# Lookups of 512 samples at once, and the rounded table blocks multiplied ahead of the rests

### What is the reference?

```python
e = jnp.stack([tbl_0[ids[:, 0]], ..., tbl_25[ids[:, 25]]], axis=1)
combined = jnp.concatenate([dense_output[:, None, :], e], axis=1)      # 2048 x 27 x 128
interactions = jnp.einsum('bfd,bgd->bfg', combined, combined)
iu, ju = jnp.triu_indices(27, k=1)
z = jnp.concatenate([dense_output, interactions[:, iu, ju]], axis=1)
h = jnp.concatenate([z, dense_output], axis=1)                          # 2048 x 607
h = jnp.maximum(h @ W_top1 + b_top1, 0.0)                               # 512
h = jnp.maximum(h @ W_top2 + b_top2, 0.0)                               # 256
y = h @ W_top3                                                          # 1
```

### Which lines change?

- Tables are divided in two sets. After the first pairs, each lookup serves 512 samples (two pairs) of one table: the lookups of one step are five tables of the one set for pairs (s, s+1), those of the next step four tables of the other set. Matmuls then have 512 columns in place of 256. The lookups of pair 0 have 256 columns, and so have five of pair 1 and the four of the last step.
- `features` holds two pairs in one 32-slot pitch, shifted by five slots.
- A one-hot buffer keeps its size. A lookup of 512 samples is cut in chunks of 3 to 5 blocks, each chunk one buffer, made and released by itself.
- Within a chunk all `table_hi` blocks are multiplied first, then all `table_lo` blocks. In pair 0 the first need only the rounded table, and the second wait part by part (4 blocks) for the split.
- The pairs that take an eleventh-field lookup in place of a gather are 3 and 4 (before: 1 and 2).
- SyncE's index loads become rings of five places of 512 columns; indices are laid out by the host in the order of the loads and of the samples in `features`.
- The loop over pairs is written out on all engines.

```diff
-EXTRA_PAIRS = (1, 2)
+EXTRA_PAIRS = (3, 4)
...
+EVEN_FIRST, ODD_FIRST = (4, 5, 6, 7, 8), (0, 1, 2, 3)
+SHIFT = 5
...
+LOOKUPS = (
+    [(k, (0,)) for k in range(K1H)],
+    [(k, (1,)) for k in EVEN_FIRST] + [(k, (2, 1)) for k in ODD_FIRST],
+    [(k, (2, 3)) for k in EVEN_FIRST],
+    [(k, (4, 3)) for k in ODD_FIRST] + [(K1H, (4, 3))],
+    [(k, (4, 5)) for k in EVEN_FIRST],
+    [(k, (6, 5)) for k in ODD_FIRST],
+    [(k, (6, 7)) for k in EVEN_FIRST],
+    [(k, (7,)) for k in ODD_FIRST],
+)
...
+def plan_chunks():
+
+    chunks = []
+    for s, made in enumerate(LOOKUPS):
+        for i, (k, pairs) in enumerate(made):
+            begin = 0
+            while begin < KTS[k]:
+                room = [SLOT_BLOCKS[(len(chunks) + n) % ONEHOT_SLOTS] // len(pairs) for n in range(ONEHOT_SLOTS)]
+                left = KTS[k] - begin
+                count = next(n for n in range(1, 2 * ONEHOT_SLOTS) if sum((room * 2)[:n]) >= left)
+                size = min(room[0], -(-left // count))
+                chunks.append((s, i, begin, begin + size))
+                begin += size
+    return chunks
...
 # VectorE
-            def make_onehot(s, k, first):
...
+            def make_onehot(c):
+                s, i, begin, end = CHUNKS[c]
+                k, pairs = LOOKUPS[s][i]
+                width, blocks_made = PAIR * len(pairs), end - begin
+                load, col, end_col = ids_at(s, i)
+                dve.wait_ge(ids_loaded[load % ID_PLACES], 16 * (load // ID_PLACES + 1))
+                if c >= ONEHOT_SLOTS:
+                    dve.wait_ge(chunk_multiplied, c - ONEHOT_SLOTS + 1)
                 dve.tensor_tensor(
...
+                    onehot[c % ONEHOT_SLOTS][0:KROWS, 0:blocks_made * width].rearrange("p (t c) -> p t c", c=width),
+                    ids[0:KROWS, col:end_col].unsqueeze(1).broadcast_to([KROWS, blocks_made, width]),
+                    numbers(KTS[k])[:, begin:end].unsqueeze(2).broadcast_to([KROWS, blocks_made, width]),
                     ALU.is_equal).then_inc(onehot_made, 1)
...
-            for k in range(EARLY):
-                make_onehot(1, k, False)
...
+            make_onehot(chunks_of_pair(1)[0])
...
 # TensorE
-            def look_up(s, k, first):
-                pe.wait_ge(onehot_made, lookups_before(s) + k + 1)
-                if first:
-                    pe.wait_ge(table_split, parts_split(k))
...
-                for kt in range(KTS[k]):
-                    for part, table in enumerate((table_hi[k], table_lo[k])):
-                        last_mm = pe.matmul(lookup_bank(k)[:, 0:PAIR], table[0:KROWS, kt, :],
-                                            onehot[k % ONEHOT_SLOTS][0:KROWS, kt, :],
-                                            start=kt + part == 0, stop=kt + part == KTS[k])
-                last_mm.then_inc(lookup_done, 1)
+            def look_up(s, i):
+                k, pairs = LOOKUPS[s][i]
+                sums = lookup_sums(s, i)
+                if s == 0:
+                    pe.wait_ge(table_hi_ready, k + 1)
...
+                for c in chunks_of(s, i):
+                    _, _, begin, end = CHUNKS[c]
+                    pe.wait_ge(onehot_made, c + 1)
+                    for kt in range(begin, end):
+                        pe.matmul(sums, table_hi[k][0:KROWS, kt, :], onehot_block(c, kt), start=kt == 0, stop=False)
+                    for kt in range(begin, end):
+                        if s == 0:
+
+                            pe.wait_ge(table_split, next(n for n, _, part_end in parts_of(k) if kt < part_end) + 1)
+                        last_mm = pe.matmul(sums, table_lo[k][0:KROWS, kt, :], onehot_block(c, kt),
+                                            start=False, stop=kt + 1 == KTS[k])
+                    last_mm.then_inc(chunk_multiplied, 1)
```

More of the change, by code:

```diff
@@ L51 @@
 ONEHOT_SLOTS = 3
-ID_PARTS = ((0, 1), (1, 3), (3, 6), (6, 10))
+SLOT_BLOCKS = KTS[0:ONEHOT_SLOTS]
+EVEN_FIRST, ODD_FIRST = (4, 5, 6, 7, 8), (0, 1, 2, 3)
+SHIFT = 5
+EXTRA_AT = len(ODD_FIRST)
+DENSE_AT = EXTRA_AT + 1
+GATHERED_AT = DENSE_AT + 1
+EVEN_FIRST_AT = GATHERED_AT + NGATHER - 1
+TABLE_AT = {k: n for n, k in enumerate(ODD_FIRST)} | {k: EVEN_FIRST_AT + n for n, k in enumerate(EVEN_FIRST)} | {
+    K1H: EXTRA_AT}
 EARLY = 2
@@ L82, in is_extra @@
 def is_extra(s):
-    return s in EXTRA_PAIRS if isinstance(s, int) else False
+    return s in EXTRA_PAIRS
 def extras_before(s):
-    return sum(p < s for p in EXTRA_PAIRS) if isinstance(s, int) else len(EXTRA_PAIRS)
+    return sum(p < s for p in EXTRA_PAIRS)
+LOOKUPS = (
[8 more added lines that the diff above has]
+)
@@ L90, in lookups @@
 def lookups(s):
-    return K1H + is_extra(s)
+    return len(LOOKUPS[s])
 def lookups_before(s):
-    return K1H * s + extras_before(s)
+    return sum(lookups(p) for p in range(s))
+def plan_chunks():
[11 more added lines that the diff above has]
+    return chunks
@@ new lines, with chunks_of, chunks_of_pair, plan_ids @@
+CHUNKS = plan_chunks()
+def chunks_of(s, i):
+    return [c for c, chunk in enumerate(CHUNKS) if chunk[0:2] == (s, i)]
+def chunks_of_pair(s):
+    return [c for c, chunk in enumerate(CHUNKS) if chunk[0] == s]
+def plan_ids():
+    loads = [(0, 0, 1)]
+    for s, made in enumerate(LOOKUPS):
+        i = 1 if s == 0 else 0
+        while i < len(made):
+            both = i + 1 < len(made) and len(made[i][1]) + len(made[i + 1][1]) == 2
+            loads.append((s, i, i + 1 + both))
+            i += 1 + both
+    return loads
@@ new lines, with load_width, ids_at, groups_after @@
+ID_LOADS = plan_ids()
+ID_PLACES = 5
+EARLY_LOADS = 2
+ID_COLS = 2 * PAIR
+def load_width(n):
+    s, begin, end = ID_LOADS[n]
+    return sum(PAIR * len(LOOKUPS[s][i][1]) for i in range(begin, end))
+def ids_at(s, i):
+    n = next(n for n, (of, begin, end) in enumerate(ID_LOADS) if of == s and begin <= i < end)
+    begin = ID_COLS * (n % ID_PLACES) + PAIR * (i - ID_LOADS[n][1])
+    return n, begin, begin + PAIR * len(LOOKUPS[s][i][1])
+def groups_after(s, i):
+    late = groups(s) - lookups(s)
+    return range(max(i + late, 0) if i else 0, max(i + late + 1, 0))
@@ L98, in groups, with first_slot @@
+def first_slot(s):
+    return SHIFT * (s % 2)
 def groups(s):
@@ L133, in build @@
         table_hi = [sbuf(f"table_hi{k}", [128, KTS[k], D], f32r) for k in range(NTABLES)]
-        onehot = [sbuf(f"onehot{i}", [128, KTS[i], PAIR], f32r) for i in range(ONEHOT_SLOTS)]
-        ids = sbuf("ids", [128, NTABLES * PAIR], i16)
+        onehot = [sbuf(f"onehot{i}", [128, SLOT_BLOCKS[i] * PAIR], f32r) for i in range(ONEHOT_SLOTS)]
+        ids = sbuf("ids", [128, ID_PLACES * ID_COLS], i16)
         row_idx = sbuf("row_idx", [128, sum(KT_OF)], i32)
@@ L193, in staged_hi, with lookup_sums, in_gram_bank, onehot_block @@
             return t_bank[bank_of[n] - 2][0:KROWS, 0:kt, :]
-        def lookup_bank(k):
-            return x_bank[k % 2] if k < K1H else g_bank[0]
+        def lookup_sums(s, i):
+            if (s, i) == (1, EARLY):
+                return t_bank[TBANKS - 1][:, 0:PAIR // TILE, :].rearrange("d f p -> d (f p)")
+            bank = g_bank[0] if in_gram_bank(s, i) else x_bank[i % 2]
+            return bank[:, 0:PAIR * len(LOOKUPS[s][i][1])]
+        def in_gram_bank(s, i):
+            return i == lookups(s) - 1 and lookups(s) % 2 == 0
+        def onehot_block(c, kt):
+            s, i, begin, end = CHUNKS[c]
+            width = PAIR * len(LOOKUPS[s][i][1])
+            return onehot[c % ONEHOT_SLOTS][0:KROWS, width * (kt - begin):width * (kt - begin + 1)]
         def transpose_banks(s, u):
-            return TBANKS - 1 if isinstance(s, int) and s == 0 and u == 0 else TBANKS
+            return TBANKS - 1 if s == 0 and u == 0 else TBANKS
         def numbers(kt):
@@ L206, in build @@
         gathered = [[sem(f"gathered{u}_{g}") for g in range(NGRP)] for u in range(2)]
-        ids_loaded = [sem(f"ids_loaded{i}") for i in range(len(ID_PARTS))]
+        ids_loaded = [sem(f"ids_loaded{i}") for i in range(ID_PLACES)]
         row_idx_made = sem("row_idx_made")
@@ L244, in build @@
         block = ctx.enter_context(nc.Block())
[L246 to L252, removed]
         def bank_blocks(u, i, j):
@@ L271, in _, with load_ids, load_ids_of @@
         def _(sp):
[L272 to L283, removed]
+            def load_ids(n):
+                if n >= ID_PLACES:
+                    s, _, end = ID_LOADS[n - ID_PLACES]
+                    sp.wait_ge(onehot_made, chunks_of(s, end - 1)[-1] + 1)
+                begin = sum(load_width(m) for m in range(n))
+                place, width = ID_COLS * (n % ID_PLACES), load_width(n)
+                sp.dma_start(ids[:, place:place + width], ids_onehot[0:1, begin:begin + width].broadcast_to([128, width])
+                             ).then_inc(ids_loaded[n % ID_PLACES], 16)
+            def load_ids_of(s, some=slice(None)):
+                for n in [n for n, load in enumerate(ID_LOADS) if load[0] == s][some]:
+                    load_ids(n)
```

(136 more changed lines are left out.)

28 lines of the change are left out of this document (13 added, 15 removed).

### Where does the old version spend its time?

How to read it: one execution, slowest core, us unless ns; L and a number is a source line. 1 busy time by engine, 2 the same in 40 slices (tenths; PEclk the granted TensorE clock), 3 DMA queues, 4 the chain that set the end, 5 groups by cost and what they waited for, 6 DMA issues and landing times.

```text
span 365.1 us, 9935 instructions
## 1 busy us (share of the span) xinstructions
PE 347.9 (95%) x4090; PEld 323.7 (89%) x4090; DVE 247.2 (68%) x245; ACT 185.7 (51%) x383; POOL 256.5 (70%) x278
## 2 busy tenths in 40 slices
PE   6977788999999999999999999999999999999997
PEld 5876788998899988998899988998899988998886
DVE  6999978939589294956669294956669294963130
ACT  2898547355534545444644545444643545444553
POOL 5777777777777777777777777777777777777020
PEclk9999999999999999999999999999999999999999
DMA  6992733342142312432233411432133311312110
GB/s 189 371 337 77 252 102 91 89 124 59 52 121 59 126 52 61 123 101 75 59 92 85 128 53 50 125 94 83 50 92 87 122 56 52 108 53 59 41 25 2
DMA packets 21222, 36.28 MB, mean 99 GB/s; under 512 B 6712, under 2 KB 13322, under 8 KB 21194
## 3 DMA queue, kind: packets, MB, share of 16 engines
q0 software_dynamic: 8704, 17.62, 16.9%
q1 hardware_dynamic: 12490, 18.26, 15.9%
HBM read 32.71 MB, written 0.01 MB: 90 GB/s over the span
## 4 chain that ended last, share of the span: by engine, by line
PE 83%; DVE 9%; DMA 3%; issue 2%; ACT 1%; SPq 1%; DVEq 0%
PE x_bank L640 35%; PE g_bank L682 15%; PE x_bank L713 11%; PE t_bank L656 8%; PE x_bank L728 7%; DVE onehot L433 6%; PE x_bank L701 4%; DMA table_raw<-tbl 3%; DVE table_lo L421 3%; PE g_bank L640 1%; PE t_bank L728 1%; PE x_bank L734 1%; DVE blocks L447 1%; PE g_bank L713 1%; SPq L274 0%
## 5 line engine op out<-in xcount | busy, mean ns | idle before, releaser
L393 POOL DMA_INDIRECT rows<-tbl,index x268 | 253.7, 947 | 83.0 <-issue 78.9
L433 DVE TENSOR_TENSOR onehot<-ids,row_number 128x2048 fp32r<-128x2048 int16 (+1 forms) x74 | 178.7, 2469 | 18.8 <-PE x_bank L640 16.9
L640 PE MATMUL x_bank<-onehot,table_hi 128*128 128x256 f32 x624 | 154.9, 289 | 8.3 <-issue 4.4
L640 PE MATMUL x_bank<-onehot,table_lo 128*128 128x256 f32 x624 | 151.3, 283 | 0.0
L640 PEld LDWEIGHTS x_bank<-onehot,table_hi 128*128 128x128 f32 x624 | 119.4, 191 | 13.0 <-issue 12.1
L640 PEld LDWEIGHTS x_bank<-onehot,table_lo 128*128 128x128 f32 x624 | 119.7, 192 | 0.0
L565 ACT ACTIVATE features<-x_bank 128x256 f32<-128x256 f32 x72 | 45.7, 635 | 84.9 <-PE x_bank L640 84.0
L447 DVE COPY blocks<-g_bank 26x208 f32<-26x208 f32 x128 | 46.6, 364 | 56.2 <-PE g_bank L682 52.0
L682 PEld LDWEIGHTS g_bank<-features 128*58 128x58 f32 x2048 | 57.6, 133 | 9.3 <-issue 4.3
L682 PE MATMUL g_bank<-features 128*58 128x52 f32 x2048 | 61.3, 217 | 2.6 <-ACT features L517 1.5
L529 ACT ACTIVATE blocks<-g_bank 26x208 f32<-26x208 f32 x128 | 43.2, 338 | 24.1 <-PE g_bank L682 22.1
(11 more groups left out here) (45 smaller groups left out, 125.5 us busy)
## 6 DMA issues: line engine op xcount, KB each, us to landing
rows<-tbl,index POOLq DMA_INDIRECT x268, 2.5
table_raw<-tbl SPq DMA_DIRECT2D x6, 512.0 KB, 12.6
table_raw<-tbl SPq DMA_DIRECT2D x4, 640.0 KB, 12.7
ids<-ids_onehot SPq DMA_DIRECT2D x8, 256.0 KB, 3.8
ids<-ids_onehot SPq DMA_DIRECT2D x8, 192.0 KB, 3.4
ids<-ids_onehot SPq DMA_DIRECT2D x8, 128.0 KB, 3.3
dense_feature<-dense_t SPq DMA_DIRECT2D x8, 128.0 KB
dense<-dense_t SPq DMA_DIRECT2D x8, 128.0 KB, 2.5
```

The costliest lines, as they stand in the source:

```text
L393: pool.indirect_dma_start(out=rows[u][:, n, :], out_offset=None, in_=tables[GATHER_FIELDS[n]], in_offset=bass.IndirectOffsetOnAxis(ap=inde ...
L433: dve.tensor_tensor(onehot[k % ONEHOT_SLOTS][0:KROWS, :, :], ids[0:KROWS, PAIR * k:PAIR * (k + 1)].unsqueeze(1).broadcast_to([KROWS, KTS[k ...
L640: last_mm = pe.matmul(lookup_bank(k)[:, 0:PAIR], table[0:KROWS, kt, :], onehot[k % ONEHOT_SLOTS][0:KROWS, kt, :], start=kt + part == 0, st ...
```

### How long did it take before?

| | before |
|---|---|
| time, median of 3 (lowest to highest) | 366.91 us (366.42 to 367.13) |
| the profiled execution's own time | 366.87 us |
| its span in the profile | 365.1 us |
| TensorE matmul busy | 347.9 us (95%) |
| VectorE busy | 247.2 us (68%) |
| ScalarE busy | 185.7 us (51%) |
| GpSimd busy | 256.5 us (70%) |
| chain that ended last, TensorE's share | 83% |
| of it, lookups (L640) in `x_bank` | 35% |
| chain, VectorE's share | 9% |

### What was predicted before the run?

TensorE was taken to set the pace from about 64 us on: 366.9 - 16.2 (wider lookups) + 3 (step 0, net) + 1.3 (waits in later fills) = 355.0 us, range 349.5 to 361.5.

### What happened to the run time?

New time over old: 0.9891, so faster.

The changed kernel takes 362.56 us (362.41 to 363.16) where the kernel before takes 366.91, each the median of five runs: 4.35 us less, a ratio of 0.9891 (95% interval 0.9877 to 0.9905). The forecast was 355.0 us, range 349.5 to 361.5. The direction was right; the gain is little more than a third of what was forecast. The profiled execution took 362.56 us, with a span of 360.8 us.

What follows compares the result with a forecast made beforehand.

Steps and rivals of the forecast that it cites:

- TensorE sets the pace from 64 us on: From about 64 us TensorE bounds the steps, which repeat every 41.26 us, with lookups gapless at 0.120 us a matmul.
- without any gain from them: Case in which wide matmuls gain nothing from their 512 columns: 365 us for the kernel.
- the price of a wide matmul: Lookups on TensorE: a 512-column matmul at 0.215 to 0.216 us, against 0.240 us for two of 256 columns, 10% less.
- its second case: A wide matmul keeps its share of fixed cost and takes 0.227 us: 360 us for the kernel.
- the forecast's term: Fills of pairs 2 to 7: 114.7 us becomes 89.9 us wide and 8.6 us narrow, 16.2 us less.
- Step 0 was sized too small: Step 0 fills 114 units in place of 88, bounded by VectorE: 7.2 us more, about +3 us net.
- earlier start: Step 0: one one-hot matrix less before the first products gives back 2.7 us, a shorter split wait in pair 0 1.4 us.
- One-hots in later fills: Later fills: VectorE nearly level with TensorE, 84 units some 23 us against some 20.7 us; 1.3 us of waits added.
- the gathers stay off the path: Gathers, like ScalarE's copies, were claimed to stay off the path; no time was added for them.
- The way to slower: One-hot chunks late in every fill, each step waiting some 3 us for VectorE, no column gain: about 371 us; slower 0.06.

### Why was the prediction right in direction and wrong in size?

**The main cause of the gain is the columns, and they pay about 2.6 us.** Doing each 512-column matmul as two of 256, with everything else as changed, took 365.15 us in place of 362.56. The order within a lookup is worth 0.8 to 1.2 us (put back alone: 363.34 us), and the schedule without either 0.5 us (366.36 us against 366.86). The forecast that TensorE sets the pace from 64 us on, and that a faster lookup therefore shortens the steps, held. Steps 1 to 6 (a step multiplies one pair of tiles and then looks up the next) together became 8.9 us shorter, but 5.1 us of that came with every matmul halved as well: there it is mostly lookups that moved from these steps to step 0, which became longer.

By the forecast's prices the columns were worth 10.0 us, and without any gain from them it named 365. With all matmuls halved the kernel took 365.15, so nearly the whole miss of 7.5 us lies in the columns. That the rest agrees so well is partly luck: step 0 cost more than forecast, and the later steps gained more from the move.

**The step that failed first is the price of a wide matmul.** The forecast took 0.216 us, from layer 1's fp32 matmuls, assuming that these stream as long as fp32r ones of twice the columns. (Layer 1's row of six entries is three matmuls of the kernel, each with two entries of 256 columns; it says nothing of fp32r.) In the changed kernel a wide matmul starts every 0.2295 us. With the other engines idle, 256, 384 and 512 columns took 0.121, 0.174 and 0.228 us: 0.053 us for each 128 columns and about 0.014 us that every matmul pays, with the same weights throughout too. Two matmuls made one save that fixed part once, 0.0105 us of 0.240 inside the kernel: 4% and not 10%. On the 416 wide matmuls behind step 0 the difference of 0.0135 us is 5.6 us, most of the 7.5 us. The forecast named the price near 0.227 as its second case, 360 us; its likeliest case was an assumption from another kind of matmul.

The Trainium skill, page "TensorE: Matmul & The Clock Gate", section "Back-to-back issue gap", gives N/2.4 + 2.5 ns for a single matmul on a warm array, which is 216 ns at 512 columns, and for a stream of weight loads and matmuls of that width some 131 ns. The trace agrees with neither for these fp32r matmuls: 228 ns alone, 229.5 ns in the kernel. The measurement decides; by the page's first figure the forecast's term would have stood.

At 0.0105 us a matmul the columns should still have paid 4.4 us (416 of them). They paid 2.6 to 3.0, in part because a faster TensorE runs into VectorE: the step with the most lookups gained 0.2 us from wide matmuls in place of 1.0, and became 1.2 us shorter when half the one-hots were left out. The rest of that difference is not isolated.

**Step 0 was sized too small.** A unit is one block of one table for 256 samples. Step 0 now looks up 114 of them in place of 88, and VectorE's one-hots were taken to bound it. The forecast charged 7.2 us for the 26 more and took 4.1 us off for an earlier start, some 3 us net. The first layer of step 1 started 4.6 us later (83.46 against 78.90). It is the earlier start that was wrong: the first half of pair 0's products ended 1.6 us sooner (44.90 against 46.54) and not 4.1, and the rest of the stage grew by 6.2 us where 7.2 was charged. VectorE makes one-hots there without a pause for 24.3 us, and narrow or wide matmuls made little difference to the end of the stage (83.25 and 83.46). With half the one-hots left out the stage ended at 80.72.

**One-hots in later fills: nearly as forecast.** VectorE was called nearly level with TensorE, and 1.3 us were added for waits. With half the one-hots left out the step of 92 units became 1.2 us shorter and the three all-wide steps of 84 units 0.2 us each, 1.9 us together.

With measured terms the forecast's sum reads 366.9 - 10.6 + 4.6 + 1.7 = 362.6 us: at 0.2295 us the later fills would have saved 10.6 us in place of 16.2, and they saved 8.9. The 1.7 us is what is left over, near the 1.9 us that half the one-hots cost there.

**That the gathers stay off the path is true of the changed kernel only just.** The forecast gave them no price, with GpSimd busy 70% of the span. But a gather starts every 1.25 us, of which 0.945 us count as busy and 0.30 us as idle "issue": 268 of them fill 2.7 to 337 us, in the kernel before, in the changed one and with half the one-hots. The next to last gather starts at 335.62 us before and 335.12 us after. Its rows are taken to land 2.6 us later, as the trace with half the one-hots shows for the same gather. TensorE wants them in the middle of these eight transposes, at about 342.5 us before and 338.2 us after:

```profile
342.11 1.04 PE L656 MATMUL t_bank<-ident,rows 128*128 128x128 f32 x8
```

```profile
337.79 1.04 PE L743 MATMUL t_bank<-ident,rows 128*128 128x128 f32 x8
```

So the slack was some 4.3 us and is now some 0.5, or 0.1 if the rows land after 3.0 us, the median of all gathers on the page after: the change spent nearly all there was. With half the one-hots left out TensorE reached this place 4.2 us sooner, waited 4.0 us for the rows, then ran for a while at a granted clock of 0.62, and the kernel took 364.33 us; with two gathers a tile left out as well it took 358.39. Had a wide matmul cost 0.216 us, TensorE would have come up to 5.6 us sooner into the same wait. No run had such matmuls; by these numbers 355.0 us could not have been reached with these gathers.

**The way to slower** (one-hots late in every fill, about 371 us) did not happen; late one-hots cost more than 1 us in step 0 and in the step of 92 units only, by the run with half of them left out.

What stays open: what the fixed 0.014 us of a matmul is. It is neither the other engines nor a change of weights from one matmul to the next; that the weights are loaded before every matmul was not varied.

### What carries over to other kernels?

Price a wider matmul by matmuls of the same type at two widths, not by another type's pace: what widening saves is the part of the pace that does not depend on columns. Before calling an engine slack by its busy share, look at the distance between its instructions' starts: GpSimd, which here issued at a fixed interval from start to end with its idle time put down to "issue", was full at 70% busy, and had a finishing time of its own that a faster TensorE ran into. When work is moved between steps, charge it at the price of the engine that bounds the step it goes to, and take nothing off for an earlier start without following which wait ends last there.

### What did the runs show of the hardware that was not expected?

A 128-row gather by GpSimd takes 1.25 us from start to start (0.945 us busy and 0.30 us between), and its rows landed 2.6 us after the start where TensorE waited for them. 36 fp32r matmuls of 128 columns took 0.11 us each and of 256 columns 0.12 us: going from 256 columns to 128 hardly gains anything. A wait of 4.0 us cost TensorE more than the wait: over the next 4 us its granted clock was 0.62, and the profiled execution ended 1.4 us later than that of the kernel that had reached the same place 4.2 us later without waiting.
